# A third buffer and unchained, paced parts for the index broadcast of a deformable attention; ScalarE's one-hots in mid-unit; weight pieces moved behind transposes

### What is the reference?

```python
x = x + L0(groupnorm(x))          # deformable attention, below
x = x + L1(groupnorm(x))          # 3x3 conv, its kernel mixed per image by a softmax
t = t + causal_attention(layernorm(t))
t = t + mixture_of_experts(layernorm(t))
t = t + linear_attention(layernorm(t))
t = t + spectral_mixer(t)         # one of four variants, picked by argmax(log_weights + gumbel)

# L0, deformable sampling, per image, group (4), tap (9) and pixel (256):
py, px = pixel + tap offset + learnt offset
g = the four corners around (py, px) of k and of v       # a gather
out = bilinear mix of the corners * mask
attn = softmax(q . k_sampled over the 9 taps); out = attn @ v_sampled
```

### Which lines change?

There are three index buffers in place of two; the third lies in a part of `stu_fq` that is unused then. Each unit's broadcast goes in four parts of 288 KB; a part waits for a sample group of the unit two before, and for no other part. ScalarE's two one-hot operations for the next unit stand after the second and third sample group in place of the fourth and fifth. The sum `x2` stands ahead of `wpick` and `nwpick` on VectorE; on TensorE the turn of `x2` stands ahead of "selection", "mixer middle" behind the fillers after `eps`, and "mixer low" behind the attention's last matmul, with ScalarE's piece `sl` behind the copies of the turned probabilities.

```diff
@@ -124,7 +124,7 @@
         wcol = sb("wcol", [P, 1])
         wpick = sb("wpick", [P, P])
         nwpick = sb("nwpick", [P, P])
-        stu, fq = stu_fq[:, 0:STU], stu_fq[:]
+        stu, fq, spare_index = stu_fq[:, 0:STU], stu_fq[:], stu_fq[:, 4096 - J * P // 2:].bitcast(BF16)
         c, f, p1, p2, p3 = columns(cst, CST), columns(front, FRONT), columns(l1, L1), columns(l2, L2), columns(l3, L3)
         ident = c["ident"]
         identb = sb("identb", [P, P], BF16)
@@ -277,7 +277,7 @@
         d_den = sem("loaded_denominators")
         d_moe_out, d_lin_out, d_stu_out = (sem(n + "_split_stored") for n in ("moe", "lin", "stu"))
         d_moe_in, d_lin_in, d_stu_in = (sem(n + "_split_loaded") for n in ("moe", "lin", "stu"))
-        d_ix = (sem("index_loaded_even"), sem("index_loaded_odd"))
+        d_ix = tuple(sem(f"index_loaded_{i}") for i in range(3))
         s_bc = sem("index_spread")
         s_bce = sem("index_copied")
         s_oh = sem("onehot_ready")
@@ -354,7 +354,7 @@
         kvv = kv[:].rearrange("p (j n) -> p j n", j=2)
         tabv = table[:].rearrange("p (q r s n) -> p q r s n", q=2, r=3, s=B * G)
         ohv = onehot[:].rearrange("p (u q j n) -> p u q j n", u=2, q=2, j=J)
-        ixb = indexb[:].rearrange("p (u j n) -> p u j n", u=2, j=J)
+        ixb = [b.rearrange("p (j n) -> p j n", j=J) for b in (indexb[:, 0:J * P], indexb[:, J * P:], spare_index)]
         gv = gath.rearrange("p (r a s d) -> p r a s d", r=2, a=2, s=NH * J)
         tok = lambda ap: ap.rearrange("p (t c) -> p t c", t=T)
         tokhb = lambda ap: ap.rearrange("p (h b c) -> p h b c", b=B, h=NH)
@@ -406,6 +406,8 @@
 
         groups = lambda u: GRP * (u + 1)
         OWN = J // 4
+        PARTS = 4
+        index_parts = lambda u: PARTS * ((u + 2) // 3)
 
         SB = (2, 3, 4, 5)
         ROWS = T * J // 3
@@ -489,17 +491,13 @@
             sp.dma_start(rows_d.rearrange("(k r) n -> r k n", k=3), idx_rows[:].rearrange("r (k n) -> r k n", k=3)).then_inc(d_rows, 16)
             sp.wait_ge(d_rows, 16)
             for u in range(1, T):
-                if u >= 2:
-                    sp.wait_ge(s_oh, 2 * (u - 1))
-                if u >= 3:
-                    sp.wait_ge(s_oa, u - 2)
-                for third in range(3):
-                    if u > 1 and third:
-                        sp.wait_ge(d_ix[u % 2], 16 * (3 * ((u - 1) // 2) + third))
-                    js = slice(third * J // 3, (third + 1) * J // 3)
-                    sp.dma_start(ixb[:, u % 2, js, :].rearrange("p j n -> p (j n)"),
-                                 rows_d[u * J:(u + 1) * J, :][js].rearrange("j n -> (j n)").unsqueeze(0).broadcast_to([P, J // 3 * P]))\
-                        .then_inc(d_ix[u % 2], 16)
+                for part in range(PARTS):
+                    if u >= 2:
+                        sp.wait_ge(s_gp, GRP * (u - 2) + part + 1)
+                    js = slice(part * J // PARTS, (part + 1) * J // PARTS)
+                    sp.dma_start(ixb[u % 3][:, js, :].rearrange("p j n -> p (j n)"),
+                                 rows_d[u * J:(u + 1) * J, :][js].rearrange("j n -> (j n)").unsqueeze(0).broadcast_to([P, J // PARTS * P]))\
+                        .then_inc(d_ix[u % 3], 16)
 
             def rows_first(ap):
                 return ap.rearrange("t c n -> c t n")
@@ -680,7 +678,7 @@
 
             def index_group(i):
                 act.wait_ge(s_bc, i + 1)
-                nc.scalar.activation(ixb[:, 0, 4 * i:4 * i + 4, :].rearrange("p j n -> p (j n)"),
+                nc.scalar.activation(ixb[0][:, 4 * i:4 * i + 4, :].rearrange("p j n -> p (j n)"),
                                      ps[:, IB[i % 3], :], ACT.Copy).then_inc(s_bce, 1)
 
             index_group(0)
@@ -743,10 +741,10 @@
 
             def distances(u):
 
-                act.wait_ge(d_ix[u % 2], 48 * ((u + 1) // 2))
+                act.wait_ge(d_ix[u % 3], 16 * index_parts(u))
                 if u >= 2:
                     act.wait_ge(s_gp, groups(u - 2))
-                nc.scalar.activation(ohv[:, u % 2, 1, J - OWN:, :], ixb[:, u % 2, J - OWN:, :], ACT.Abs, bias=npidx[:])\
+                nc.scalar.activation(ohv[:, u % 2, 1, J - OWN:, :], ixb[u % 3][:, J - OWN:, :], ACT.Abs, bias=npidx[:])\
                     .then_inc(s_oa, 1)
 
             def own_one_hots(u):
@@ -761,9 +759,9 @@
                 weights_prepared(u)
                 for i in range(GRP):
                     sample_group(u, i)
-                    if u + 1 < T and i == GRP - 2:
+                    if u + 1 < T and i == 1:
                         distances(u + 1)
-                    if u + 1 < T and i == GRP - 1:
+                    if u + 1 < T and i == 2:
                         own_one_hots(u + 1)
 
             unit_exp(T - 2)
@@ -796,7 +794,6 @@
             act.wait_ge(aw.sem, aw["taps"])
             copy(stu3[:, 0, :], stu_raw[:], aw, "sh")
             split(stu3, 1, stu_ps, "sm", "s1")
-            split(stu3, 2, stu_ps, "sl", "s2")
 
             act.wait_ge(t3.sem, t3["lnT"])
             copy(ln_ch, ps[:, 0, 0:N], a3, "lnT")
@@ -816,6 +813,7 @@
             for b in (0, 2):
                 act.wait_ge(t3.sem, t3[f"pt{b}"])
                 copy(prob_t[:, b * 3 * P:(b + 1) * 3 * P], ps[:, b, 0:3 * P], a3, f"pt{b}")
+            split(stu3, 2, stu_ps, "sl", "s2")
 
             def middle(v, a, q):
 
@@ -1032,13 +1030,13 @@
                 if u == 0:
                     dve.wait_ge(s_bce, 5 if half == 0 else 9)
                 else:
-                    dve.wait_ge(d_ix[u % 2], 48 * ((u + 1) // 2))
+                    dve.wait_ge(d_ix[u % 3], 16 * index_parts(u))
                 if u >= 2 and half == 0:
                     dve.wait_ge(s_gp, groups(u - 2))
                 for q in range(2):
                     if q and half and u:
                         js = slice(js.start, J - OWN)
-                    ins = nv.tensor_scalar(ohv[:, u % 2, q, js, :], ixb[:, u % 2, js, :], c["pidx"][:, q:q + 1],
+                    ins = nv.tensor_scalar(ohv[:, u % 2, q, js, :], ixb[u % 3][:, js, :], c["pidx"][:, q:q + 1],
                                            None, ALU.is_equal)
                     if between:
                         between[q](u - 2)
@@ -1266,14 +1264,14 @@
             nv.tensor_tensor(out=wscale[:], in0=wsel[:], in1=c["bmask"], op=ALU.mult).then_inc(vz.sem, vz.step("wrow"))
             dve.wait_ge(vz.sem, vz["wrow"])
             nv.reduce_sum(wcol[:], wscale[:], axis=AX.X).then_inc(vz.sem, vz.step("wcol"))
+            dve.wait_ge(a2.sem, a2["y1"])
+            nv.tensor_tensor(out=x2, in0=x1[:], in1=y1, op=ALU.add).then_inc(v2.sem, v2.step("x2"))
             dve.wait_ge(vz.sem, vz["wcol"])
             nv.tensor_scalar(wpick[:].rearrange("p (r e) -> p r e", r=4),
                              c["fold"].unsqueeze(1).broadcast_to([P, 4, C]), wcol[:], None, ALU.mult)\
                 .then_inc(vz.sem, vz.step("wpick"))
             dve.wait_ge(vz.sem, vz["wpick"])
             nv.tensor_scalar(nwpick[:], wpick[:], -1.0, None, ALU.mult).then_inc(vz.sem, vz.step("nwpick"))
-            dve.wait_ge(a2.sem, a2["y1"])
-            nv.tensor_tensor(out=x2, in0=x1[:], in1=y1, op=ALU.add).then_inc(v2.sem, v2.step("x2"))
             dve.wait_ge(t2.sem, t2["x2T"])
             nv.tensor_copy(x2t[:], ps[:, 5, 0:N]).then_inc(v2.sem, v2.step("x2t"))
             dve.wait_ge(v2.sem, v2["x2t"])
@@ -1711,19 +1709,18 @@
                 ins = mm(ps[:, 4, 0:N], wmix_bd[:, t * P:(t + 1) * P], xp[:, t // 3:t // 3 + H, t % 3:t % 3 + W],
                          start=t == 0, stop=t == K2 - 1)
             ins.then_inc(t2.sem, t2.step("conv"))
-            weights_prepared("selection")
+            occupied(2, 7)
             pe.wait_ge(v2.sem, v2["x2"])
             for h in range(NH):
                 ins = nc.tensor.transpose(ps[:, 5, h * P:(h + 1) * P], x2[:, h * P:(h + 1) * P], ident)
             ins.then_inc(t2.sem, t2.step("x2T"))
+            weights_prepared("selection")
 
 
             occupied_after(v2, ("x2t", 3), bank=7)
             occupied_after(v3, ("cen", 3), bank=7)
+            occupied_after(v3, ("eps", 2), bank=7)
             weights_prepared("mixer middle")
-            occupied_after(v3, ("eps", 2), bank=7)
-            weights_prepared("mixer low")
-            pe.wait_ge(aw.sem, aw["sl"])
             pe.wait_ge(v3.sem, v3["ln"])
             for h in range(NH):
                 ins = nc.tensor.transpose(ps[:, 0, h * P:(h + 1) * P], ln[:, h * P:(h + 1) * P], ident)
@@ -1736,6 +1733,7 @@
                 ins = mm(ps[:, 3, h * P:(h + 1) * P], ln_ch[:, h * P:(h + 1) * P], p2["wv"])
             ins.then_inc(t3.sem, t3.step("vt"))
             pe.wait_ge(a3.sem, a3["qc"])
+            pe.wait_ge(aw.sem, aw["sm"])
             pe.wait_ge(v3.sem, v3["kc"])
             for b in range(B):
                 rows = slice(b * C, (b + 1) * C)
@@ -1770,6 +1768,7 @@
                     occupied(4, 5)
                 ins = mixed_values(b)
```

(1 more changed line is left out.)

### What does the profiler show before the change?

The page is one execution under the profiler, slowest core; times in us unless marked ns, Lnnn a source line. Parts: engine busy times, 40 slices in busy tenths (PEclk is TensorE's granted clock), DMA queues, the critical chain, the costliest instruction groups (busy, mean ns, idle before and its releaser), DMA issues.

```text
span 232.2 us, 6715 instructions
## 1 busy us (share of the span) xinstructions
PE 199.0 (86%) x2887; PEld 137.7 (59%) x2887; DVE 166.0 (71%) x371; ACT 105.2 (45%) x264; POOL 38.2 (16%) x53
## 2 busy tenths in 40 slices
PE   7899889999489699898797778668886979989995
PEld 2477488898489699644263426242322738546994
DVE  2699999689598897996686274779699748567001
ACT  2524987669467947732104361320499500046000
POOL 4923000041230330300000201315100000110000
PEclk9999999999979979979999999999999999999999
DMA  6650442443353630000133130000220090000000
GB/s 180 201 163 3 124 160 74 151 169 102 136 149 131 184 93 3 12 18 14 33 104 112 36 87 3 0 0 0 62 57 0 6 342 35 0 0 3 0 0 23
DMA packets 10093, 17.23 MB, mean 74 GB/s; under 512 B 3734, under 2 KB 5677, under 8 KB 9936
## 3 DMA queue, kind: packets, MB, share of 16 engines
q1 hardware_dynamic: 9920, 16.52, 23.6%
q10 hardware_dynamic: 144, 0.30, 0.4%
HBM read 16.03 MB, written 0.78 MB: 72 GB/s over the span
## 4 chain that ended last, share of the span: by engine, by line
PE 33%; DVE 32%; DMA 14%; ACT 10%; issue 5%; POOL 3%; POOLq 0%; SPq 0%; DVEq 0%
PE ps L1499 27%; DMA indexb<-index_rows 13%; POOL arena L585 2%; DVE arena L1407 2%; PE ps L1786 2%; DVE arena L1404 2%; PE ps L1787 2%; DVE onehot L1041 2%; ACT indexb L683 2%; DVE att L1093 2%; DVE arena L445 2%; DMA cst<-in_cst 1%; ACT indexb L638 1%; DVE dots L1069 1%; ACT onehot L755 1%
## 5 line engine op out<-in xcount | busy, mean ns | idle before, releaser
L1499 PE MATMUL ps<-table,onehot 128*128 128x64 bf16 x1728 | 54.5, 197 | 7.8 <-DVE onehot L1041 7.1
L1499 PEld LDWEIGHTS ps<-table,onehot 128*128 128x128 bf16 x1728 | 53.9, 101 | 9.3 <-issue 4.1
L1499 PE MATMUL ps<-spare 128*128 128x512 bf16 (+1 forms) x180 | 47.9, 390 | 7.3 <-ACT onehot L638 1.9
L1499 PEld LDWEIGHTS ps<-spare 128*128 128x128 bf16 x180 | 15.6, 102 | 29.6 <-issue 3.3
L698 ACT ACTIVATE arena<-ps 128x512 f32<-128x512 f32 (+1 forms) x40 | 21.5, 552 | 16.3 <-PE ps L1499 15.9
L1041 DVE TENSOR_SCALAR onehot<-indexb,cst 128x2304 bf16<-128x2304 bf16 (+1 forms) x32 | 23.0, 746 | 6.5 <-DMA indexb<-index_rows 6.1
L1499 PE MATMUL ps<-arena 128*32 128x66 f32 (+5 forms) x380 | 22.7, 255 | 2.0 <-DVE arena L1407 1.5
L445 POOL TENSOR_TENSOR arena<-arena,w4p 128x288 f32<-128x288 f32 x18 | 13.9, 800 | 62.9 <-DVE arena L445 62.9
L1499 PEld LDWEIGHTS ps<-arena 128*32 128x32 f32 (+2 forms) x380 | 19.5, 136 | 4.9 <-DVE arena L1407 2.0
L578 POOL TENSOR_TENSOR rstd<-var_eps,cst 128x4 f32<-128x4 f32 (+2 forms) x9 | 8.8, 982 | 77.1 <-DVE var_eps L918 44.5
L638 ACT ACTIVATE indexb<-comp 128x128 bf16<-128x128 f32 x6 | 1.9, 309 | 35.2 <-DVE comp L930 35.2
(11 more groups left out here) (283 smaller groups left out, 334.1 us busy)
## 6 DMA issues: line engine op xcount, KB each, us to landing
indexb<-index_rows SPq DMA_DIRECT2D x21, 384.0 KB, 3.9
arena<-in_toep SPq DMA_DIRECT2D x1, 2120.5 KB, 8.6
l<-in_l SPq DMA_DIRECT2D x1, 646.5 KB
onehot<-lin_split SPq DMA_DIRECT2D x6, 96.0 KB
stu_fq<-in_stu SPq DMA_DIRECT2D x1, 560.0 KB, 3.7
table<-stu_split SPq DMA_DIRECT2D x7, 70.0 KB, 2.0
l<-in_l SPq DMA_DIRECT2D x1, 384.0 KB, 6.2
onehot<-in_turn SPq DMA_DIRECT2D x6, 64.0 KB, 2.0
```

The costliest lines, as they stand in the source:

```text
L1499: return nc.tensor.matmul(out_ap, lhsT, rhs, start=start, stop=stop)
```

### How fast was the old version?

| | before |
|---|---|
| time, median of 3 | 233.61 us |
| profiled execution, its own time | 233.97 us |
| its span | 232.2 us |
| PE / DVE / ACT busy, share of span | 86% / 71% / 45% |
| granted TensorE clock, mean of the span | 0.978 |

### Did it help?

The kernel now needs 2.8% less time.

The changed kernel takes 226.48 us, the median of four runs (225.08 to 228.04), beside 233.73 us for the kernel before in the same sitting. The ratio is 0.9721, with a 95% interval of 0.9664 to 0.9777: 7 us faster. The profiled execution took 226.85 us, its span is 225.1 us (232.2 before), and its mean granted clock is 0.985 (0.978).

The account below looks back on a forecast made before the run. VectorE, held up by the index broadcast, was taken to bound the sampling stage. 233.6 - 6.3 (units) - 1.5 (behind them) = 225.8 us, put at 226.2 us for orders not followed; 8 in 10 between 223.3 and 229.8 us.

Parts of the forecast that it names:

- VectorE is the limit, with a round of about 7.7 us: Sampling stage: with the broadcast early, VectorE's round of about 7.7 us still exceeds TensorE's 7.2 us per unit.
- All 6.1 us of waits for the DMA go, less 1.2 us for waits on TensorE's samples: Sampling units: VectorE's four index broadcast waits, 6.1 us, vanish; 1.2 us is deducted because early units also wait for TensorE.
- ScalarE's earlier one-hots are worth 1.4 of the 2.0 us of waits for exponentials: Sampling units: one-hots in mid-unit let exponentials run when their peaks come, saving 1.4 of VectorE's 2.0 us of waits.
- The last part lands about 4 us after the fourth group, in time even if parts overlap: Index broadcast: the last part lands about 4 us after the fourth sample group, ahead of VectorE's next round.
- Behind the units 1.5 us: 1.1 us at x2 and 0.4 us at the layer norm: After the units: x2 skips nwpick and selection matmuls, 1.1 us; layer norm's transpose skips a ScalarE piece, 0.4 us.
- Sum: Whole kernel: 233.6 less 6.3 us in the units and 1.5 us behind them, some lost to unfollowed orders: 226.2 us.
- The way to the other side: Sampling units: late overlapping parts stall ScalarE about 2 us in each of five units, leaving 236 us; slower by over 1%: 0.04.

### Why the prediction came out right, and where two of its steps did not

The main cause of the measured gain, 233.73 to 226.48 us, is that VectorE, which sets the pace of the eight sampling units, no longer waits for the index broadcast. It waited 6.1 us for this DMA before and not at all after. The runs tell three conditions of it apart.

- The parts of a broadcast must be in flight together. With three parts of 384 KB that each waited again for the landing of the one before, and the rest of the change kept, the kernel took 233.52 us (ratio 0.9986), as slow as before. ScalarE, which asks early there, bore most of the waits for the DMA, 14.7 us, and VectorE 4.0 us.
- They must not come all at once. With only that chain removed from the old kernel, three parts then being issued together, it took 232.66 us (ratio 0.9910). The waits for the DMA were gone in its profiled execution, the slowest of ten, but VectorE's waits for ScalarE were 8.0 us in place of 3.0, and TensorE stopped for 3.5 us with no wait named.
- ScalarE's one-hots in mid-unit add to it. With these alone put back late the kernel took 228.68 us, still 4.6 us under the kernel before in its sitting.

As a ladder of medians: 233.06 us for the kernel before in the later sitting; 232.66 us unchained; 230.38 us with four parts together, ScalarE's one-hots early and the new order behind the units, in two buffers; 227.06 us with the parts paced; 226.48 us with the third buffer. By these medians the largest single step is the pacing. Each step is uncertain, as the intervals of neighbours overlap; the whole gain is not.

**VectorE is the limit, with a round of about 7.7 us.** Right. The round is 7.64 us after, and the stage of units shrank by 7.2 us, while VectorE's waits in it shrank by 7.3 us (9.1 to 1.8).

**All 6.1 us of waits for the DMA go, less 1.2 us for waits on TensorE's samples.** Right for this kernel. No such wait is left. VectorE's wait for the sample copies went from 1.0 to 1.8 us, so the deduction, an estimate, should have been 0.8 us. The step counted on overlap alone, though, and overlap alone does not give these 4.9 us: the old kernel with only the chain removed gained 0.4 us by the medians and 0.9% by the ratio.

**ScalarE's earlier one-hots are worth 1.4 of the 2.0 us of waits for exponentials.** Right in kind, too small: all 2.0 us went. With ScalarE's one-hots put back alone the kernel took 228.68 us, 2.2 us over the changed one, and 1.8 us of those waits came back.

**The last part lands about 4 us after the fourth group, in time even if parts overlap.** Right for the landing (3.5 us in the median, 4.4 us at most, 288 KB each). This step failed in what it left out: it put overlap at no price, and the parts have one when they come in a burst. With two buffers and the four parts issued together the kernel took 230.38 us with TensorE stopped for 6.1 us on "issue"; with two buffers and one part per sample group it took 227.06 us with 2.1 us. So the pacing, not the third buffer, is the part of the change to keep: without the third buffer the time is the same within its uncertainty. That the changed kernel did not pay for bursts was its pacing's doing, which the prediction had counted only as an early issue.

**Behind the units 1.5 us: 1.1 us at x2 and 0.4 us at the layer norm.** This step failed as a sum. The first term was right: 1.04 us. The second, 0.4 us, was worth 0.08 us: from `xg` to the transpose of the layer norm there were 4.79 us and are 4.71 us. It had been mis-sized because `ln` itself ended at 129.32 us (128.90 + 0.42), only 0.15 us before the transpose at 129.47 us that the weight piece was thought to hold back. And a loss was not foreseen: in the profiled execution the attention's value products took 1.2 us longer at a granted clock of 0.69. From the end of the units to the end of the span there are 125.15 us, and there were 124.86: no gain. With the old order behind the units put back alone the kernel took 227.33 us, which leaves the new order worth between nothing and 0.9 us. Why the clock fell there stays open. It is at the lower level from about 132.8 to 139.6 us, and in the 3 us ahead of that TensorE was busy for 1.98 us, as it was at the same place of the kernel before, 1.99 us; a fall there is in all five profiles with the new order and in one of three with the old one.

**Sum.** 226.2 us were forecast and 226.48 us measured. That it came out so close is luck in part, because its errors nearly cancel: in the profiled executions the gain was 0.9 us larger in the units (7.2 for 6.3) and 1.8 us smaller behind them (-0.3 for 1.5), and 0.4 us had been set aside for what was not followed.

**The way to the other side.** The prediction feared that late parts would stall ScalarE in mid-unit. That did not happen in the changed kernel, but the mechanism is real: with the parts chained again, in three of 384 KB, ScalarE waited 14.7 us for the index in mid-unit, and the kernel lost all of its gain.

### What carries over to other kernels?

Sum the waits of the engine that sets a stage's pace, by releaser: that sum, not a single longest wait, gave the stage's gain within 0.1 us here, and in all eight profiles the stage less that sum is the same within 0.8 us. It is a reckoning of what is left and no forecast: a wait that is taken away can come back behind another engine. With only the chain removed the waits for the DMA fell by 6.1 us and those for ScalarE rose by 5.0 us in the profiled execution. Transfers that wait for each other's landing pay the latency each time (3.5 to 3.9 us for 288 to 384 KB), so keep them in flight together, but spread their issue over the stage by events of the consumer. Try the change without its extra buffer: here no kernel with unchained parts and two buffers waited for the index, and the third buffer brought nothing that can be measured.

### What did the runs show of the hardware?

TensorE can stop for 1.2 to 1.7 us in the middle of a row of matmuls with no wait that the profile can name, during a burst of data transfers or just behind it. In the kernel with two buffers and parts issued together these were busy for 0.90 of the time and moved 341 GB/s in the two microseconds around the start of such a stop, against 0.44 and 144 GB/s for paced parts. At the next stop, of 1.29 us up to 60.18 us, the burst was already over: from 58 to 60 us the engines moved nothing.

These are waits for TensorE's next instructions, as far as a trace can show it. The queue of kind "instruction" on the same DMA engines moves single packets, 22 in the whole span with 0.36 MB together. In the stage of units the six profiles in which parts overlap have 24 stops with releaser "issue", and every one ends 2.2 to 2.6 us after the start of such a packet (the DMA view read in steps of 0.1 us). The stops also stand at the same places of the program: ahead of the same 123 matmuls TensorE stops for 1.33 us with bursts and for 0.23 us in the changed kernel. There the packet starts 1.8 us after the first of the 93 matmuls before the stop with bursts, and 0.8 us after it in the changed kernel. So the packet came late, by 1.0 us. That the data in the burst held it up is the likely reading and not shown, as the instruction queue was not varied by itself; a busy share alone does not tell, since the changed kernel's engines were busy for 0.84 of the time in 72 to 74 us too, at 220 GB/s, and its stop there was 0.64 us. What is shown is that spreading the same bytes cut the stops from 6.1 to 2.1 us in the profiled executions.

The Trainium skill's page "Runtime: NRT & Kernel Launch", section "Instruction fetch mechanics", says that the sequencer fetches its instructions in blocks through a DMA queue of its own while it executes, and that the cost is mostly hidden. The paced kernels agree with that nearly, with 1.0 to 2.1 us of stops in their units; the one with bursts, with 6.1 us, does not.

The granted clock followed the gaps. In the kernel before it was 0.80 from 64 to 66 us and 0.50, the lower level, from 66 to 68 us, behind a gap of 3.61 us on TensorE that ends at 64.46 us, and 0.90 from 66 to 100 us as a whole; it was 1.00 there once the gaps were closed. The Trainium skill's page "TensorE: Matmul & The Clock Gate", section "What's actually happening", says that the clock is set by how busy the array has been; the units agree with it, while the fall in the attention came behind a stretch in which TensorE was as busy as in the kernel before (3.66 and 3.67 us of the 5 us ahead of it), so that it does not follow from that alone here.
